# Edge attention on one core: VectorE's dependent steps of different blocks woven together, logits computed apart from values

### What is the reference?

```python
h = _layernorm(x, ln1_g, ln1_b)                 # x was itself normalised and passed through relu
Q, K, V = (h @ WQ.T, h @ WK.T, h @ WV.T)
deg, coords = x[:, -4], x[:, -3:]
s_concat = jnp.concatenate([(deg[dst] - deg[src])[:, None], coords[dst] - coords[src]], axis=-1)
xi = jax.nn.relu(Q[dst] + K[src] + s_concat @ WS.T)
logits = xi @ w_a
max_per = jnp.full((n,), -1e+30, x.dtype).at[dst].max(logits)
exp_s = jnp.exp(logits - max_per[dst])
denom = jnp.zeros((n,), x.dtype).at[dst].add(exp_s)
alpha = exp_s / (denom[dst] + 1e-09)
v_mix = V[src] + xi @ WE.T
z = jnp.zeros_like(x).at[dst].add(alpha[:, None] * v_mix)
z = z * (1.0 + jax.nn.sigmoid(deg[:, None] * w_g + b_g))
```

### What was edited?

VectorE's functions are split into single steps, and its list now alternates steps of different blocks, so that between a step and the one that reads its output there stand steps of other chains. The running sum is done one turn later (lag 12 in place of 11) and GpSimd's write of the output rows too (13 in place of 12). TensorE computes the four logits of a block in a group of their own ahead of the transposes, and only these wait for VectorE's arguments; the values no longer do. The running maximum is written where the state is stored, and the exponentials next to the weighted values, so two small ScalarE copies in each block are left out. The core of the diff:

```diff
-    def at(self, base):
-        self.base, self.n = base, 0
+    def at(self, base, n=0):
+        self.base, self.n = base, n
         return self
 
     def put(self, ins):
         self.n += 1
         return ins.then_inc(self.sem, 1)
 
-    def sync(self):
-        self.eng.wait_ge(self.sem, self.base + self.n)
+    def sync(self, n=None):
+        self.eng.wait_ge(self.sem, self.base + (self.n if n is None else n))
...
-        MH = sb("MH", [EP, SLOTS, B + 1])
         CB = sb("CB", [EP, SLOTS, B])
-        A, XE = sb("A", [EP, SLOTS, 2, B]), sb("XE", [EP, SLOTS, 2, B])
-        Wt = sb("Wt", [EP, 2, B, HW])
+        A = sb("A", [EP, SLOTS, B, 2])
+        Wt = sb("Wt", [EP, SLOTS, B, HS])
...
-            run_steps(pool, NB, [(0, fetch), (12, write_rows)], DEEP)
+            run_steps(pool, NB, [(0, fetch), (13, write_rows)], DEEP)
...
             def values(st):
                 p = st.slot % 2
+                need(pe, weighed, st.m - 1)
+                for t in range(B):
+                    nc.tensor.matmul(pV[p][0:EP, t * P:(t + 1) * P], hT[:, st.slot, 0, t * EP:(t + 1) * EP], W["WVT"][:, :], start=True, stop=False)
+                    last = nc.tensor.matmul(pV[p][0:EP, t * P:(t + 1) * P], xiT[:, p, t * EP:(t + 1) * EP], W["WET"][:, :], start=False, stop=True)
+                last.then_inc(v_done, 1)
+
+            def logits(st):
                 pe.wait_ge(xi_ready, st.m + 1)
-                need(pe, weighed, st.m - 1)
                 need(pe, args_steps, st.m * K_ARGS)
                 for t in range(B):
-                    xi = xiT[:, p, t * EP:(t + 1) * EP]
-                    nc.tensor.matmul(pV[p][0:EP, t * P:(t + 1) * P], hT[:, st.slot, 0, t * EP:(t + 1) * EP], W["WVT"][:, :], start=True, stop=False)
-                    nc.tensor.matmul(pV[p][0:EP, t * P:(t + 1) * P], xi, W["WET"][:, :], start=False, stop=True)
-                    last = nc.tensor.matmul(pL[0:EP, t:t + 1], xi, k.col["w_a"][:, :], start=True, stop=True)
-                last.then_inc(v_done, 1)
-
-            run_steps(pe, NB, [(7, turn), (8, project), (9, values)], DEEP)
+                    last = nc.tensor.matmul(pL[0:EP, t:t + 1], xiT[:, st.slot % 2, t * EP:(t + 1) * EP], k.col["w_a"][:, :], start=True, stop=True)
+                last.then_inc(lg_done, 1)
+
+            run_steps(pe, NB, [(9, logits), (7, turn), (8, project), (9, values)], DEEP)
...
-                act.activation(XE[:, s], A[:, s], ACT.Exp).then_inc(exp_done, 1)
+                act.activation(Wt[:, s, :, C:HS], A[:, s], ACT.Exp).then_inc(exp_done, 1)
...
-                need(act, main_steps, (st.m - 1) * K_MAIN)
-                need(act, st_out[st.wslot], 16 * st.wk)
-                act.activation(ST[:, st.wslot, :, HW], MH[:, s, 1:B + 1], ACT.Copy)
-                act.activation(Wt[:, p, :, C], XE[:, s, 0], ACT.Copy)
                 for t in range(B):
-                    last = act.activation(Wt[:, p, t, 0:C], pV[p][0:EP, t * P:(t + 1) * P], ACT.Copy, scale=XE[:, s, 0, t:t + 1])
+                    last = act.activation(Wt[:, s, t, 0:C], pV[p][0:EP, t * P:(t + 1) * P], ACT.Copy, scale=Wt[:, s, t, C:C + 1])
                 last.then_inc(weighed, 1)
...
-            def carry(st):
-
-                s = st.slot
-                v.wait_ge(old_in[st.wslot], 16 * (st.wk + 1))
-                v.wait_ge(inner_in[s], 16 * (st.k + 1))
-                need(v, carry_steps, st.m * K_CARRY)
-                c = ck.at(st.m * K_CARRY)
-                for t in range(B):
+            def carry(t):
+
+                def one(st):
+                    s = st.slot
+                    if t == 0:
+                        v.wait_ge(old_in[st.wslot], 16 * (st.wk + 1))
+                        v.wait_ge(inner_in[s], 16 * (st.k + 1))
+                    c = ck.at(st.m * K_CARRY, t)
+                    need(v, carry_steps, st.m * K_CARRY + t)
                     stand_alone(v, carry_passed)
                     c.put(v.copy_predicated(XX[:, st.wslot, B + t], KB[:, s, t:t + 1].to_broadcast([EP, P]),
                                             XX[:, st.wslot, B + t - 1] if t else back_row[:, :]))
-                    c.sync()
+                return one
...
-            def centre(st):
-                s = st.slot
-                v.wait_ge(u_ready, st.m + 1)
-                need(v, centre_steps, st.m * K_CENTRE)
-                c = cc.at(st.m * K_CENTRE)
-                c.put(v.tensor_scalar(eps2[:, :], V[:, st.wslot, 0], EPS, None, ALU.mult))
-                for i in range(R):
+            def centre(i):
+
+                def one(st):
+                    c = cc.at(st.m * K_CENTRE, i + 1 if i else 0)
+                    if i == 0:
+                        v.wait_ge(u_ready, st.m + 1)
+                        need(v, centre_steps, st.m * K_CENTRE)
+                        c.put(v.tensor_scalar(eps2[:, :], V[:, st.wslot, 0], EPS, None, ALU.mult))
                     c.put(v.bn_stats(bnu[:, i], XX[:, st.wslot, i]))
-                c.sync()
-                moments(v, c, bnu, mu[:, st.wslot], V[:, st.wslot, 1], tmpu, eps=eps2[:, :])
+                return one
+
+            m0, q0, m1, q1 = bnu[:, :, 1], bnu[:, :, 2], bnu[:, :, 4], bnu[:, :, 5]
+
+            def centre_sums(st):
+                c = cc.at(st.m * K_CENTRE, R + 1)
+                c.sync()
+                c.put(v.tensor_tensor(tmpu[:, 0], m0, m1, ALU.add))
+                c.put(v.tensor_tensor(tmpu[:, 1], m0, m1, ALU.subtract))
+                c.put(v.tensor_tensor(tmpu[:, 2], q0, q1, ALU.add))
+
+            def centre_mean(st):
+                c = cc.at(st.m * K_CENTRE, R + 4)
+                c.sync()
+                c.put(v.tensor_scalar(mu[:, st.wslot], tmpu[:, 0], 0.5, None, ALU.mult))
+                c.put(v.tensor_tensor(tmpu[:, 1], tmpu[:, 1], tmpu[:, 1], ALU.mult))
...
-            def args(st):
-                s, prev = st.slot, (st.slot - 1) % SLOTS
-                v.wait_ge(v_done, st.m + 1)
+            def args_head(st):
+                s, prev = st.slot, (st.wslot - 1) % DEEP
+                v.wait_ge(lg_done, st.m + 1)
                 v.wait_ge(offset_in[s], 16 * (st.k + 1))
+                need(v, st_out[st.wslot], 16 * st.wk)
                 need(v, args_steps, st.m * K_ARGS)
                 need(v, exp_done, st.m - 3)
                 c = ca.at(st.m * K_ARGS)
-                lg = pL[0:EP, 0:B]
-                c.put(v.tensor_tensor(MH[:, s, 0:1], MH[:, prev, B:B + 1], MH[:, prev, B:B + 1], ALU.max))
-                c.sync()
-                for t in range(B):
-                    c.put(v.scalar_tensor_tensor(MH[:, s, t + 1:t + 2], MH[:, s, t:t + 1], NB_[:, s, t:t + 1], pL[0:EP, t:t + 1], ALU.add, ALU.max))
-                    c.sync()
-                c.put(v.tensor_tensor(CB[:, s], MH[:, s, 0:B], NB_[:, s, :], ALU.add))
-                c.put(v.tensor_tensor(A[:, s, 0], lg, MH[:, s, 1:B + 1], ALU.subtract))
-                c.sync()
-                c.put(v.tensor_tensor(A[:, s, 1], CB[:, s], MH[:, s, 1:B + 1], ALU.subtract))
+                c.put(v.tensor_tensor(CB[:, s, 0:1], ST[:, prev, B - 1, HW:HS], NB_[:, s, 0:1], ALU.add))
+
+            def top(t):
+
+                def one(st):
+                    s, w, prev = st.slot, st.wslot, (st.wslot - 1) % DEEP
+                    c = ca.at(st.m * K_ARGS, t + 1)
+                    if t:
+                        c.sync()
+                    c.put(v.scalar_tensor_tensor(ST[:, w, t, HW:HS], ST[:, w, t - 1, HW:HS] if t else ST[:, prev, B - 1, HW:HS], NB_[:, s, t:t + 1],
+                                                 pL[0:EP, t:t + 1], ALU.add, ALU.max))
+                return one
+
+            def args_out(st):
+                s, w = st.slot, st.wslot
+                c = ca.at(st.m * K_ARGS, B + 1)
+                c.sync()
+                c.put(v.tensor_tensor(CB[:, s, 1:B], ST[:, w, 0:B - 1, HW], NB_[:, s, 1:B], ALU.add))
+                c.put(v.tensor_tensor(A[:, s, :, 0], pL[0:EP, 0:B], ST[:, w, :, HW], ALU.subtract))
+
+            def args_last(st):
+                s, w = st.slot, st.wslot
+                c = ca.at(st.m * K_ARGS, B + 3)
+                c.sync()
+                c.put(v.tensor_tensor(A[:, s, :, 1], CB[:, s], ST[:, w, :, HW], ALU.subtract))
                 assert c.n == K_ARGS, c.n
 
-            def main(st):
-                s, w, prev, p = st.slot, st.wslot, (st.wslot - 1) % DEEP, st.slot % 2
-                v.wait_ge(weighed, st.m + 1)
+            def state(t):
+
+                def one(st):
+                    s, w, prev = st.slot, st.wslot, (st.wslot - 1) % DEEP
+                    if t == 0:
+                        v.wait_ge(weighed, st.m + 1)
+                    c = cm.at(st.m * K_MAIN, t)
+                    need(v, main_steps, st.m * K_MAIN + t)
+                    before = ST[:, w, t - 1, 0:HW] if t else ST[:, prev, B - 1, 0:HW]
```

(129 more changed lines are left out.)

### What does the profiler show before the change?

One profiled execution on the slowest core, in us unless ns is written; L12 is line 12 of the kernel. 1 busy time (PEld: TensorE's weight loads), 2 busy tenths in 40 slices (PEclk: granted clock), 3 DMA queues, 4 the chain that ended last, 5 costly groups with the idle time before them and its releaser, 6 DMA issues. The chain is left out here.

```text
span 6595.1 us, 122681 instructions
## 1 busy us (share of the span) xinstructions
PE 5410.3 (82%) x24185; PEld 3635.9 (55%) x24185; DVE 5604.3 (85%) x22412; ACT 3459.7 (52%) x8649; POOL 3313.0 (50%) x3183
## 2 busy tenths in 40 slices
PE   5999899999969999998487887776999999999500
PEld 3555466666657777776366666664444444444200
DVE  6999778888877888888788888886999999999776
ACT  3666566666643233232688787885544555445300
POOL 1222377777737777776455555553344444444200
PEclk9999999999987887787677677776999999999855
DMA  6999867666644444443222222221222222222599
GB/s 216 365 362 362 309 204 219 215 213 214 212 133 137 134 134 132 132 135 108 61 74 71 70 70 71 71 69 59 101 95 95 95 98 98 95 95 95 186 402 391
DMA packets 781617, 1055.17 MB, mean 160 GB/s; under 512 B 230869, under 2 KB 387196, under 8 KB 781260
## 3 DMA queue, kind: packets, MB, share of 16 engines
q1 hardware_dynamic: 670956, 835.86, 37.8%
q0 software_dynamic: 82080, 164.62, 8.7%
q10 hardware_dynamic: 28224, 51.39, 2.0%
HBM read 494.48 MB, written 573.46 MB: 162 GB/s over the span
## 5 line engine op out<-in xcount | busy, mean ns | idle before, releaser
L1533 PE MATMUL f_pH<-f_hT,F1T 128*128 128x512 f32 x1568 | 706.4, 593 | 0.0
L1539 PE MATMUL f_pF<-f_GT,F2T 128*128 128x512 f32 x1568 | 705.3, 592 | 0.0
L1152 POOL DMA_INDIRECT tab_z<-e_O,e_OB x392 | 394.8, 1007 | 463.7 <-DVE e_O L1085 278.7
L1454 POOL TENSOR_TENSOR f_r<-f_vu,half 128x4 f32<-128x4 f32 x196 | 199.6, 1018 | 791.3 <-DVE f_vu L95 791.3
L1566 ACT ACTIVATE f_GT<-f_pH,fb 128x512 f32<-128x512 f32 x784 | 538.9, 687 | 100.7 <-PE f_pH L1533 98.4
L515 ACT ACTIVATE g_signs<-g_pF,g_FB 128x392 f32<-128x392 f32 x784 | 453.9, 586 | 254.6 <-PE g_pF L477 250.7
L796 POOL DMA_INDIRECT tab_x<-g_O,g_OB x392 | 404.9, 1033 | 201.5 <-issue 171.0
L2081 POOL TENSOR_TENSOR rstd<-vpe,half 128x4 f32<-128x4 f32 x196 | 205.4, 1048 | 566.2 <-DVE vpe L95 566.2
L1196 PE MATMUL e_pV<-WVT,e_hT 128*128 128x128 f32 x784 | 283.3, 461 | 236.4 <-DVE e_A L1371 236.4
L233 POOL DMA_INDIRECT g_XS<-tab_xx,g_IB x392 | 409.4, 1044 | 133.9 <-issue 119.7
L233 POOL DMA_INDIRECT g_XS<-tab_h,g_IB x392 | 414.7, 1058 | 121.9 <-issue 121.9
(11 more groups left out here) (478 smaller groups left out, 16549.5 us busy)
## 6 DMA issues: line engine op xcount, KB each, us to landing
tab_xx<-X SPq DMA_DIRECT2D x196, 512.0 KB, 4.7
tab_st<-g_ST SPq DMA_DIRECT2D x196, 272.0 KB, 3.4
X<-in_x SPq DMA_DIRECT2D x196, 256.0 KB, 4.6
tab_h<-H1N SPq DMA_DIRECT2D x196, 256.0 KB, 4.6
tab_x<-X SPq DMA_DIRECT2D x196, 256.0 KB, 4.8
tab_z<-g_zero SPq DMA_DIRECT2D x98, 512.0 KB
f_X<-tab_x SPq DMA_DIRECT2D x196, 256.0 KB, 2.7
f_Z<-tab_z SPq DMA_DIRECT2D x196, 256.0 KB, 2.9
```

The costliest lines, as they stand in the source:

```text
L1152: pool.indirect_dma_start(k.z_t[0:N, :], bass.IndirectOffsetOnAxis(OB[:, st.slot, t:t + 1], 0), O[:, st.slot, t], None, bounds_check=last_ ...
L1533: nc.tensor.matmul(pH[c][:, :], k.F1T[:, c], hT[:, st.slot % 2], start=True, stop=True).then_inc(up_done, 1)
L1539: last = nc.tensor.matmul(pF[:, :], k.F2T[:, c], GT[:, st.slot % 2, c], start=c == 0, stop=c == 3)
```

### How fast was the old version?

| what | value |
| --- | --- |
| time, median of 3 runs | 6595.56 us (6595.14 to 6596.14) |
| the profiled execution: its own time, its span | 6596.84 us, 6595.1 us |
| edge attention: VectorE's last argument instruction (L1371), first and last start, 98 blocks | 3238.7 and 4546.1 us, so 13.48 us a block |
| in 3800 to 4000 us, inside that stage: busy TensorE, VectorE, ScalarE, GpSimd | 160.24, 170.88, 159.70, 113.70 us of 200 |
| granted TensorE clock there; DMA share | 0.71 of full speed; 0.25 |
| in 4800 to 5000 us, the feed-forward stage: TensorE busy, granted clock | 189.73 us of 200, 1.00 |

### Did it help?

New time over old: 0.9615, so faster.

| what | before | after |
| --- | --- | --- |
| time, median | 6595.35 us (6589.73 to 6596.14, 4 runs) | 6339.52 us (6337.34 to 6344.15, 4 runs) |
| ratio, 95% interval | 1 | 0.9615 (0.9598 to 0.9631) |
| span of the profiled execution | 6595.1 us | 6336.6 us |
| busy in 3800 to 4000 us: TensorE, VectorE, ScalarE, GpSimd | 160.24, 170.88, 159.70, 113.70 us | 165.44, 174.90, 195.69, 150.75 us |
| granted TensorE clock there | 0.71 | 0.87 |

The kernel became 256 us faster.

A forecast was written before the change was run, and what follows sets the result against it. The prediction took ScalarE to bound edge attention at 11.6 us a block instead of 13.48 us: 1.88 us x 98 = 184 us saved from 6595.35 us, less a few microseconds of lag, giving 6415 us, range 6360 to 6490 us.

The forecast's parts named there:

- a dependent step costs about 0.11 us more than an independent one: VectorE, edge attention: independent steps start 0.08 us apart, dependent ones 0.19 us; weaving some 26 a block gives back 2.9 us.
- waits that stand ahead of every step: VectorE's woven steps: waits now ahead of every step may cost some of the gain; no size given.
- VectorE's own block, about 10.2 us: VectorE, edge attention: with its instruction count unchanged, weaving could bring a block from 13.48 to about 10.2 us.
- three copies at 0.15 us: VectorE's three dependent copies in a block: weaving removes their 0.15 us gaps, some 0.4 us more.
- ScalarE becomes the pace: Edge attention: ScalarE, which waited 2.41 us for VectorE, then sets the pace at 11.6 us a block.
- ScalarE's block was put at 11.6 us: ScalarE, edge attention: 11.6 us a block with some jitter, saving 1.88 us x 98 = 184 us.
- some 0.45 us of jitter: ScalarE's block: an allowance for jitter between the 11.15 us read and the 11.6 us expected.
- the 11.15 us without jitter: ScalarE's block: 11.36 us of nearly gapless running, about 11.15 us without the two copies.
- a cost of the extra lag: End of edge attention: the later running sum costs a few microseconds, once.
- the bound that the prediction gave for ScalarE without jitter, 6370 us: Whole kernel: if ScalarE runs without jitter, the time is near 6370 us.
- Had each woven step drawn the 0.15 us gap: VectorE: 30 steps would cost 4.5 us against some 3.4 us given back; near 6700 us; slower given chance 0.03.
- Had TensorE stayed at half clock: TensorE, edge attention: at half clock its 12.06 us a block bounds the kernel, giving near 6460 us.

### Why was the prediction right in its mechanism and missed the time?

**The main cause.** Weaving VectorE's dependent steps gave the gain. With VectorE's order alone put back, and all else of the change kept, the kernel took 6582.33 us, against 6339.52 us with the woven order: 243 of the 256 us.

**Right: a dependent step costs about 0.11 us more than an independent one, though hardly any of it shows as idle time.** The prediction read that a small step which reads nothing of the one before starts 0.08 us after it, and one that does 0.19 us. The count of woven steps times that price forecast the half-woven kernels: with only the sum, the maximum and centring's statistics woven, 6455 us expected and 6461.04 us measured; with only the carry, the moments, the polish and the scaling woven, 6406 us expected and 6397.70 us measured. The price is not one of the smallest steps alone: four steps of the running sum in a chain took 1.51 us and started 0.39 us apart, and woven the next step starts 0.25 us after one. VectorE's count of instructions stayed (22,412 before, 22,411 after), and but for the head of the arguments so did what each does. The prediction left open whether waits that stand ahead of every step would cost some of the gain; the woven steps keep their waits and start 0.07 to 0.09 us after a small step all the same.

The Trainium skill, in "VectorE: DVE Perf Modes", section "The DRAIN you can't avoid", says that the flush between VectorE's instructions cannot be skipped by chaining without semaphores, that "the semaphore costs nothing extra here", and its section "Rules for kernel authors" says to minimise the count of instructions and not the semaphores. By that rule the weaving would give nothing, and the time would stay near the 6582.33 us of the order put back. The traces do not agree for these small steps: the distance fell from 0.19 us to 0.08 us with the same count. A sentence of the same section, that a next instruction which is not held starts earlier, agrees with the 0.08 us: such a step starts before the 0.17 us of the one in front of it are over.

**Right, with some luck: VectorE's own block, about 10.2 us.** The prediction took some 3.3 us off the mean block of 13.48 us: some 26 steps at 0.11 us, and three copies at 0.15 us. By the counts behind the two half-woven kernels it is 21 steps, and the copies are worth 0.26 us each, which comes to nearly as much, 3.1 us. Where VectorE has fallen behind at the turn of its loop and then waits for nobody but its own issue, it shows its own pace. The timeline of VectorE in the kernel after, its first step of four blocks and one wait among them:

```profile
3643.51 0.16 DVE L1409 TENSOR_TENSOR e_CB<-e_ST,e_start_offset 128x1 f32<-128x1 f32 x1 [3.46 <-issue]
3653.57 0.16 DVE L1409 TENSOR_TENSOR e_CB<-e_ST,e_start_offset 128x1 f32<-128x1 f32 x1 [0.19 <-issue]
3663.72 0.16 DVE L1409 TENSOR_TENSOR e_CB<-e_ST,e_start_offset 128x1 f32<-128x1 f32 x1 [0.29 <-issue]
...
3665.23 0.17 DVE L1334 TENSOR_SCALAR e_eps<-e_V 128x8 f32<-128x8 f32 x1 [0.92 <-ACT e_XX L1251]
...
3674.90 0.16 DVE L1409 TENSOR_TENSOR e_CB<-e_ST,e_start_offset 128x1 f32<-128x1 f32 x1 [0.19 <-issue]
```

The first two distances are 10.06 and 10.15 us; in the third block VectorE has caught up, waits 0.92 us for ScalarE, and takes 11.18 us. These blocks have no stop of the loop in them. In the kernel before, such a block took (113.10 - 2.61) / 8 = 13.81 us, by the two rows shown below, so some 3.7 us came back where 3.3 us were forecast; the mean of 13.48 us, which is lower, made up for it.

**Right: ScalarE becomes the pace.** It is busy 195.69 of 200 us in the kernel after, where it was 159.70. Taking 1.41 us of its work out of each block (the gate's logarithm and second exponential left out) made the kernel 37 us faster, 6302.09 us.

**The step that failed: ScalarE's block was put at 11.6 us, and with it 1.88 us x 98 = 184 us saved.** Measured were 10.96 us a block, on the same instruction that stood 13.48 us apart before: 2.52 us x 97 = 244 us. Two things were off in that term.

First, the prediction added some 0.45 us of jitter, 44 us over 98 blocks, to the 11.15 us that it read for ScalarE, and named no row for it. ScalarE waits only 7.4 us in 600 us, 0.14 us a block, and not at random: it waits once in each turn of the loop, behind a stop of VectorE.

Second, the 11.15 us without jitter were themselves set against the wrong block, and the saving came out 16 us too small (2.33 us x 98 = 228 us). They were read inside the unrolled loop and subtracted from a mean over all 98 blocks, and blocks in the loop are longer than that mean. Two starts of VectorE's first step at a turn of the loop in the kernel before, eight blocks apart:

```profile
3648.34 0.16 DVE L1363 TENSOR_TENSOR e_MH<-e_MH 128x1 f32<-128x1 f32 x1 [2.61 <-issue]
...
3761.44 0.16 DVE L1363 TENSOR_TENSOR e_MH<-e_MH 128x1 f32<-128x1 f32 x1 [2.61 <-issue]
```

That is 113.10 / 8 = 14.14 us a block in the loop, against the mean of 13.48 us. In the kernel after, three turns of the loop went from 3643.51 to 3913.01 us, 269.50 / 24 = 11.23 us, against the mean of 10.96 us. So ScalarE's 11.15 us was nearly right for the loop, but had to be set against 14.14 us there: 2.9 us saved in a block of the loop, less in the blocks ahead of it and behind it, and 2.52 us in the mean. That the reading came so close is in part luck: it ran from the first start of a block to its last end, while the next block starts 0.12 us before that end (in the kernel after a block without a wait takes 11.06 us from start to start), and it left out the wait at the turn of the loop, which is of the same size.

**Not seen: a cost of the extra lag.** A few microseconds were expected at the end, because the running sum is done one turn later. The way from the start of the stage to the first block's transposed rows became 7.6 us shorter, and the way from the last block's to VectorE's last output rows 7.1 us shorter. What the lag costs by itself no run shows. With these 15 us and the 16 us above, the bound that the prediction gave for ScalarE without jitter, 6370 us, was 30 us too high.

**The ways in which it could have been slower did not come.** Had each woven step drawn the 0.15 us gap that dependent copies showed, the time would have been near 6700 us; in the woven order not even the copies have it. Had TensorE stayed at half clock, it would have been near 6460 us; its granted clock rose from 0.71 to 0.87, and it waits 90.0 us of 600 for ScalarE. That its values no longer wait for VectorE's arguments adds little: with the logits among the values again and the woven order kept, the kernel took 6352.47 us, 13 us more, with intervals that overlap.

**What stands next.** With ScalarE's block shortened by 1.41 us the kernel gained only 37 us, since GpSimd's eight issues of indirect transfers then leave no gap: a block took 10.54 us in the mean of all, and 10.97 us in the loop. VectorE's own 10.1 us, with some 0.4 us for its stop at each turn of the loop, would come after that.

### What carries over to other kernels?

Read the price of a dependence from the distance between starts, not from the idle column: here 0.19 us against 0.08 us at each step, of which only 0.03 us showed as idle, and 21 steps and three copies in a block hid more than 3 us behind an engine that looked 85% busy. When an in-order engine sets the pace with chains of small steps, alternate steps of different blocks, and bound the gain by the next engines' work in a block, here ScalarE's 11.1 us and GpSimd's 11.0 us in the loop. Take that bound and the time that it is subtracted from out of the same stretch, since a mean over all blocks mixes the loop with the turns ahead of and behind it. And give jitter a size only where a row shows one: here 44 us of the 76 us that were missed were a term without one.

### What did the runs show of the hardware that was not expected?

At each turn of its unrolled loop (eight blocks) VectorE stands still for a time that the profile puts down to nothing but issue: 2.61 us before, and 3.46, 4.73, 3.54 and 3.46 us at four turns in a row after. With the same steps put back chain behind chain it was 2.71 to 2.97 us. In the kernel after, all six waits of ScalarE in 3600 to 4200 us, 1.15 to 1.42 us each, stand behind such stops of VectorE, one behind each; the first, behind the stop that ended at 3643.51 us:

```profile
3651.24 0.21 ACT L1243 ACTIVATE e_Y<-e_V 128x16 f32<-128x16 f32 x1 [1.18 <-DVE e_V L1361]
```

What causes the stop, and why it grew, was not tried.

GpSimd issues one indirect transfer of 128 rows in about 1.30 us (1.00 us and a gap of 0.30 us), gathers and writes alike. Single ones take longer: with the gate shortened, the eight of a block come to 11.01 us in the rows shown, one of them 1.83 us from its start to the next. That was out of sight at 13.48 us a block, and is the next limit at 10.96 us.
